# The row of B for VectorE's next turn is spread ahead of the turn's gate product

## The diff under test

A row of B up to turn 30 is spread as before, one turn ahead. From turn 30 on, a row was spread at the start of its own turn. Now it is spread one VectorE turn earlier: in the turn of VectorE's previous product, after that turn's side work and before its early gate product. Where the turn in between is one of GpSimd's, the row is spread before that turn already. The wait for the bank (VectorE's previous product) is unchanged, so it now stands ahead of the gate product. What is computed is the same.

```diff
 def rows_at(q):
-    return [p for p in DVE_TURNS if p > 1 and q == (p - 1 if p <= ONE_BANK else p)]
+    return [p for p in DVE_TURNS if p > 1 and p <= ONE_BANK and q == p - 1]
+
+def row_after(q):
+    return next((p for p in DVE_TURNS if p > q), None) if q >= ONE_BANK and q in DVE_TURNS else None
...
                 side_work(q)
+                if row_after(q):
+                    if row_after(q) % NS == 0:
+                        pe.wait_ge(*upto("bc_lo", row_after(q) // NS))
+                    spread_b(row_after(q))
                 if q in EARLY_AT:
                     gate_product(EARLY_AT[q])
```

More of the change, by code:

```diff
@@ L386, in sequences @@
             side_add("pe", q)
+            if row_after(q):
+                i_next, n_next = divmod(row_after(q), NS)
+                pe.append((f"b{n_next}", i_next))
         if q in GATE_ACT:
```

## The computation

```python
def step(state, inp):
    dt_t, u_t, b_t, c_t, g_t = inp
    a = a_base[None] * (0.5 + g_t)[..., None]
    decay = jnp.exp(dt_t[..., None] * a)
    state = decay * state + dt_t[..., None] * b_t[:, None, :] * u_t[..., None]   # 256 channels x 16 states
    y_t = jnp.sum(state * c_t[:, None, :], axis=-1) + D_param * u_t
    return (state, y_t)
...
hg = jnp.einsum('bsd,eid->bsei', x, w_gate)      # the experts' gate products
hu = jnp.einsum('bsd,eid->bsei', x, w_up)
h = jax.nn.silu(hg) * hu
ye = jnp.einsum('bsei,edi->bsed', h, w_down)
```

## Where the time went without the edit

| | before |
|---|---|
| median of 3 runs (lowest to highest) | 619.26 us (617.64 to 624.27) |
| profiled execution: its time / its span | 622.43 us / 620.4 us |
| TensorE busy | 551.6 us (89%) |
| VectorE busy | 518.3 us (84%) |
| GpSimd busy | 410.6 us (66%) |
| ScalarE busy | 368.7 us (59%) |
| spreads of B, L1297: count, busy, idle before them | 58, 23.2 us, 24.7 us |
| VectorE's products with B, L2205: count, busy, idle before them | 58, 69.7 us, 8.7 us |

### Its profile

How to read it: one execution, slowest core, us unless ns; L and a number is a source line. 1 busy time by engine, 2 the same in 40 slices (tenths; PEclk the granted TensorE clock), 3 DMA queues, 4 the chain that set the end, 5 groups by cost and what they waited for, 6 DMA issues and landing times.

```text
span 620.4 us, 6656 instructions
## 1 busy us (share of the span) xinstructions
PE 551.6 (89%) x1860; PEld 312.9 (50%) x1860; DVE 518.3 (84%) x710; ACT 368.7 (59%) x644; POOL 410.6 (66%) x266
## 2 busy tenths in 40 slices
PE   6899998999989987988787679779998999899997
PEld 2443342576668533333322233334445588688885
DVE  0899997647879898999999999989897899577664
ACT  4843467876023499858656555656565567765553
POOL 2777883640050202699999989998988677575665
PEclk9899998998999989899999899889998999999999
DMA  7000004700220003232222232322222545334430
GB/s 268 0 1 1 2 0 160 322 0 2 69 69 1 1 0 98 89 101 83 71 76 77 93 91 97 110 97 86 89 93 75 197 145 166 108 120 125 124 110 17
DMA packets 24788, 53.29 MB, mean 86 GB/s; under 512 B 3057, under 2 KB 3345, under 8 KB 24241
## 3 DMA queue, kind: packets, MB, share of 16 engines
q1 hardware_dynamic: 24752, 52.88, 25.9%
HBM read 51.41 MB, written 1.46 MB: 85 GB/s over the span
## 4 chain that ended last, share of the span: by engine, by line
PE 53%; DVE 27%; POOL 6%; ACT 6%; issue 6%; DMA 1%; DVEq 0%; SPq 0%; POOLq 0%; ACTq 0%
PE ps L1257 22%; DVE arena L2232 10%; DVE arena L2205 5%; PE ps L1190 5%; POOL arena L2312 5%; PE ps L1044 2%; DVE arena L1916 2%; PE ps L1027 2%; PE ps L921 2%; PE ps L875 2%; PE ps L876 2%; PE ps L934 1%; PE ps L960 1%; PE ps L844 1%; PE ps L963 1%
## 5 line engine op out<-in xcount | busy, mean ns | idle before, releaser
L2312 POOL TENSOR_TENSOR arena<-arena 128x512 f32<-128x512 f32 (+1 forms) x120 | 218.1, 1842 | 35.6 <-DVE arena L2232 18.0
L2232 DVE TENSOR_TENSOR_SCAN arena<-ps,carry,arena 128x512 f32<-128x512 f32 x116 | 141.4, 1263 | 0.4 <-ACT ps L1722 0.4
L1722 ACT ACTIVATE ps<-arena,abase 128x512 f32<-128x512 f32 x128 | 88.1, 691 | 82.9 <-DVE arena L2232 82.7
L1190 PE MATMUL ps<-arena,core 128*128 128x512 f32 x256 | 126.2, 616 | 0.3 <-POOL arena L2312 0.2
L2479 POOL TENSOR_TENSOR h_lo<-arena,h_hi 128x512 fp32r<-128x512 f32 x68 | 88.6, 1304 | 45.6 <-ACT h_hi L1781 43.4
L1257 PE MATMUL ps<-x_parts,w_hi 128*128 128x512 f32 x208 | 83.2, 427 | 12.1 <-ACT arena L1765 6.8
L2205 DVE TENSOR_TENSOR arena<-ps,arena 128x1024 f32<-128x1024 f32 x58 | 69.7, 1203 | 8.7 <-PE ps L1297 8.6
L1190 PEld LDWEIGHTS ps<-arena,core 128*128 128x128 f32 x256 | 50.5, 198 | 37.5 <-issue 33.5
L2300 DVE TENSOR_TENSOR ps<-ps,arena 128x512 f32<-128x512 f32 x58 | 40.4, 697 | 29.3 <-PE ps L1257 24.7
L1257 PEld LDWEIGHTS ps<-x_parts,w_hi 128*128 128x128 f32 x208 | 39.4, 189 | 29.9 <-issue 10.7
L1781 ACT ACTIVATE h_hi<-arena 128x512 fp32r<-128x512 f32 x68 | 42.6, 626 | 15.4 <-DVE arena L2305 14.9
(11 more groups left out here) (290 smaller groups left out, 1127.8 us busy)
## 6 DMA issues: line engine op xcount, KB each, us to landing
arena<-c_rows SPq DMA_DIRECT2D x64, 256.0 KB, 3.1
arena<-weight_rows SPq DMA_DIRECT2D x64, 256.0 KB, 3.2
arena<-in_wB SPq DMA_DIRECT2D x2, 2048.0 KB, 12.4
arena<-in_wD SPq DMA_DIRECT2D x6, 384.0 KB, 4.0
b_row<-b_rows SPq DMA_DIRECT2D x6, 256.0 KB, 3.6
arena<-in_cstB SPq DMA_DIRECT2D x1, 1368.0 KB, 5.7
wC<-in_wC SPq DMA_DIRECT2D x1, 1056.0 KB, 17.3
x<-in_x SPq DMA_DIRECT2D x4, 256.0 KB, 4.9
```

Source lines behind the costliest of these rows:

```text
L1190: mm(bank(c + 2 * (i % 2)), CORE_("eye"), PRC[:, (2 * q + c) % PR_RING, :], start=False, stop=(n == NS - 1)).then_inc(*done(f"y{n}_{c}", i))
L1722: A(bank(6 + c), ch(DTG[:, c, :], i), ACT.Exp, scale=ABASE[:, c * NS + n:c * NS + n + 1]).then_inc(*done(f"dec{n}_{c}", i))
L2232: nc.vector.tensor_tensor_scan(ST[:, k % ST_RING, :], bank(6 + c), dbu_at(q)[:, c, :], CARRY[:, k:k + 1], ALU.mult, ALU.add).then_inc(*don ...
L2312: mul = lambda o, a, b: nc.gpsimd.tensor_tensor(o, a, b, ALU.mult)
```

## On the chip

The kernel now needs 0.51% less time.

| | before | after |
|---|---|---|
| median (lowest to highest), 10 runs each | 619.02 us (617.64 to 626.19) | 616.02 us (613.71 to 617.01) |
| ratio after / before, 95% interval | | 0.9949 [0.9931, 0.9966] |
| profiled execution: time / span | 622.43 us / 620.4 us | 616.21 us / 614.2 us |

The change takes 3.0 us.

A forecast was written before the change was run, and what follows sets the result against it. VectorE bounds the second recurrence until about 393 us; then TensorE, VectorE and GpSimd hold each other up. GpSimd's 2.4 us plus TensorE's 1.0 us give 619.3 - 3.4 = 615.9 us, range 611.0 to 620.0 us.

The forecast's parts named there:

- The 8.6 us of VectorE's waits should nearly all go: Second recurrence after about 393 us: VectorE's five waits for a spread queued behind TensorE's gate product, 8.6 us, nearly all vanish.
- GpSimd can come forward by its idle time, 2.4 us: GpSimd, following VectorE turn by turn, gains its idle time from 393 to 450 us: 1.46 + 0.96 = 2.4 us.
- 1.0 us more from TensorE's waits after 425 us: TensorE, nearly full from 425 us, gains 1.0 us of its waits for GpSimd and for ScalarE's copies.
- The sum of 3.4 us: GpSimd's 2.4 us and TensorE's 1.0 us together, taken off 619.3 us to give 615.9 us.
- More is possible if the clock rises: Between 393 and 425 us, shorter idle stretches might lift the granted clock of 0.84; no size given.
- The way to the other side: Waits for VectorE's product, now ahead of gate products, could delay them, ScalarE's copies and decays: 12.4 us, 631.7 us.

## Review

### Why the prediction was right

The prediction was 615.9 us, between 611.0 and 620.0, with 74% for a time within 1%; measured were 616.02 us against 619.02 before, a ratio of 0.9949 [0.9931, 0.9966].

**The main cause.** A turn is one of the second recurrence's 64 steps. In turns 47, 52, 56, 59 and 62 GpSimd multiplies with B, so VectorE runs four scans in a row. The row of B for VectorE's next product stood behind that turn's work in TensorE's queue: gate products that wait up to 3.2 us for ScalarE's copy of the one before, and in turn 62 the last sums and router products. VectorE came to turns 48, 57 and 63 and found no row: 2.35 + 2.35 + 2.47 of its 8.6 us of waits. Spread ahead, the row is there, and VectorE's waits are 0.8 us. The runs show which rows this needs. With only the rows past GpSimd's turns moved, the kernel took 618.11 us (0.9974 [0.9948, 1.0]), and VectorE waited one turn later instead (1.53 us in turn 58), because TensorE was still late there. With those rows and the one after each, 9 of the 28, it took 616.44 us, a ratio of 0.9945 [0.9916, 0.9973]: all of the gain. With all rows moved but the five past GpSimd's turns, it took 619.37 us (0.9999 [0.9979, 1.002]): none of it.

The waits are not worth the same. A kernel in which no row is moved and the early gate products only wait for VectorE's product of the same turn ran at full clock, as the changed one did, so their traces can be laid side by side. From VectorE's product of turn 46 to that of turn 55 it was 31.3 us there and 29.1 after the change, to the gate product of turn 61 56.6 and 53.9, and to the first gate product behind the recurrence that waits for VectorE 73.2 and 70.4. So 2.3 of the 2.8 us come from turns 48 and 53, whose waits were 1.43 and 0.57 us. Of the 2.33 us in front of turn 57, most comes back after the change: 1.29 us in front of a scan behind that product and 0.84 us in front of turn 58. The wait in front of turn 63 seems to be off the path: from the gate product of turn 61 on TensorE has no gap until its last wait of 0.8 us, and takes 16.6 us without the change and 16.5 with it.

**"The 8.6 us of VectorE's waits should nearly all go": right.** 0.8 us are left. The prediction read the cause from turn 48, a spread behind a gate product that waits for ScalarE, and took all five waits for this one kind. Nearly all of it (7.7 us) lay behind GpSimd's turns, and at turn 63 the gate product of two turns before, the sums and the router stood ahead. The 8.6 us also hold time of the clock: in two kernels whose traces have no drop and whose rows past GpSimd's turns stay where they were, the waits are 5.1 us, and the fifth one, 0.91 us in turn 49, is missing.

**"GpSimd can come forward by its idle time, 2.4 us": the step right, its size in part by luck.** From 393 to 450 us GpSimd was idle for 1.46 + 0.96 us before; after it is busy 32.00 of 32 and 25.00 of 25 us. There it is now GpSimd that has no room left. But most of these 2.4 us belong to the clock drop near 415 us in the trace that the prediction was read from. At full clock, with only the gate products held, GpSimd's waits between the products of turns 46 and 63 are 0.35, 2.05 and 0.58 us; the long one, at turn 57, was in the trace of before too (2.09 us), just behind the 450 us where the count stopped. After the change 0.73 us are left, so it came forward by 3.0 - 0.7 = about 2.2 us, near the 2.4 but at another place.

**"1.0 us more from TensorE's waits after 425 us": about right.** The wait of 1.02 us for GpSimd in front of the gate product at 456.33 is gone; the one that answers to it, at 454.52, starts without a wait. TensorE's idle time from 425 to 485 us fell from 5.6 to 4.3 us. The sum of 3.4 us stands against 3.0 measured. No run takes its two terms apart, and the first one was read from a trace with clock drops, so that the sum came this close is in part luck.

**"More is possible if the clock rises": seen in the profiled execution, not in the median.** From VectorE's product of turn 46 to the first gate product behind the recurrence that waits for VectorE it was 76.8 us before and 70.4 after, 6.4 us less. Two drops of TensorE's clock in the trace of before are part of that. With the gate products only held until VectorE's product is done, and the rows left where they were, the clock stayed at 1.00; from the product of turn 46 to that of turn 49 it was then 10.9 us instead of 12.8, and from the gate product of turn 61 to the next 4.8 instead of 6.5: 3.6 us of clock. The other 2.8 us are put down to the waits, which fits the 3.0 us of the medians; it is not shown outright, since the kernel with the held gate products is not the one before, of which no trace at full clock is there. An estimate says that the median of before has little of these drops: its span of 617.1 us, less 135.05 us behind that gate product, less 408.5 us up to turn 46 (the mean of eight traces), leaves 73.6 us (72.3 to 74.9 with the earliest and the latest of the eight), nearer to the 73.2 at full clock than to 76.8. All three traces of before were of executions over the median, at 622.43, 621.04 and 625.04 us, and all had both drops. How often a usual execution has one was not seen. A drop at the second place also came in the trace of a changed kernel, the one with only the rows past GpSimd's turns moved, and cost 1.7 us there.

**The way to the other side did not come.** The wait for VectorE's product now stands ahead of the gate products, 12.4 us by the sum, and the prediction put 631.7 us on it if all of that reached the end. With the gate products held in just this way and no row moved the kernel took 618.33 us, a ratio of 0.9975 [0.9953, 0.9997]. It is not slower: TensorE's waits for ScalarE's copies, from 393 to 485 us, were 9.1 us there against 9.6 before, so the held gate products did not make the copies late. Why that kernel is slightly faster was not settled. Part of it is the long runs of before, 4 of 29 over 622 us, of which this kernel has none in 12: without them the means differ by 0.6 us, with them by 1.3. That holding the gate products alone brings some of the 3.0 us is not ruled out.

### What to carry to other kernels

Look at what stands in an engine's queue in front of the operand that another engine needs next: here a spread of 0.4 us was late by up to 2.5 us because it stood behind work that itself waited for a third engine, and moving it ahead cost no time that a run shows. Such waits sit where the regular order is broken (here the turns that GpSimd takes over), and one that is freed alone can come back one turn later, so free the turn behind it as well. Don't count such waits at their face value: 8.6 us of them in the profile were worth 3.0 us, because part was time of a slower clock, one came back a turn later and one, it seems, lay off the path that sets the end; the idle time of the engine that must follow, here about 2.2 us of GpSimd's, is nearer to the gain. And look at whether the profiled execution is a usual one before its rows go into a sum: this one lay 3.4 us over the median.

### What the runs showed of the hardware

TensorE's clock fell to half after waits in one kernel and not in another that does the same work. In the trace of before it was idle for 3.18 us up to 414.73 us, and the granted clock was 0.50 from 415 to 420 us: the sums of y, four matmuls that take 1.88 us at full clock, took 3.62 us. TensorE in that trace:

```profile
414.73 0.77 PE L1257 MATMUL ps<-x_parts,w_hi 128*128 128x512 f32 x1 [3.18 <-ACT arena L1765]
...
416.59 3.62 PE L1190 MATMUL ps<-arena,core 128*128 128x512 f32 x4
...
421.13 1.88 PE L1190 MATMUL ps<-arena,core 128*128 128x512 f32 x4
```

In that trace one matmul of the sums of y took 592 ns in the median and 1061 ns at most. The Trainium skill, "TensorE: Matmul & The Clock Gate" (Part 1: The HAM clock gate), says that the clock has two states, full rate at 2.4 GHz and half rate at 1.2 GHz; the trace agrees, with a granted clock of 0.50 over those 5 us. After the change the same gate product waited 2.02 us, and the clock stayed at 1.00. But such a wait alone does not bring the drop: with all rows moved but those past GpSimd's turns, TensorE waited 3.34 us up to the same gate product at 415.23 us, and the clock was 1.00 from 395 to 485 us. What decides it was not found.

What a drop costs depends on where it falls. With the rows past GpSimd's turns and the next ones moved, the clock was 0.66 from 400 to 405 us; VectorE waited 0.16 us there, and from its product of turn 43 to that of turn 45 it was 7.8 us, against 7.6 with no drop. The drops near 415 and 467 us of the kernel before, where the others wait for TensorE, cost 1.9 and 1.7 us, read against the kernel with only the gate products held. The times of the kernel before have a tail that goes with the clock: of 29 runs the four longest, 622.5 to 625.3 us, have mean granted clocks of 0.959 to 0.964, and all others, 617.4 to 620.1 us, 0.970 to 0.986. After the change none of 10 runs is in such a tail (613.71 to 617.01 us, clocks of 0.972 to 0.986), and none of the 48 runs of the four other changed kernels is over 621.1 us, not even where the median did not fall.

What holds VectorE longest between turns 48 and 63 after the change is another queue of the same kind. Behind its product of turn 57 its scans of turn 56 wait 1.29 us for ScalarE's decays:

```profile
444.55 0.60 ACT L1684 ACTIVATE arena<-ps 128x512 f32<-128x512 f32 x1 [2.33 <-PE ps L1220]
445.04 0.59 ACT L1777 ACTIVATE wC<-ps 128x512 f32<-128x512 f32 x1
445.51 1.31 ACT L1734 ACTIVATE ps<-arena,abase 128x512 f32<-128x512 f32 x2
446.25 2.46 DVE L2244 TENSOR_TENSOR_SCAN arena<-ps,carry,area 128x512 f32<-128x512 f32 x2 [1.29 <-ACT ps L1734]
```

The decays (L1734) stand behind a copy that waits 2.33 us for TensorE. This was read from the trace and not tried.
